# Attention on one core: each unit begins and ends with a maxima piece, with its two scores in the middle

### What is the reference?

```python
x = x + 0.5 * moe(layernorm(x), Wg, w1, w2)      # 8 experts, top 2, relu, d_ff 1024
x = x + attention(layernorm(x), Wq, Wk, Wv, Wo)
x = x + 0.5 * moe(layernorm(x), Wg, w1, w2)

def attention(x, Wq, Wk, Wv, Wo):
    q, k, v = rope(x @ Wq), rope(x @ Wk), x @ Wv          # k, v repeated for 4 query heads each
    scores = q @ k.T / sqrt(16) + slopes * minimum(pos_k - pos_q, 0)
    scores = where(pos_k > pos_q, -inf, scores)           # causal
    return softmax(scores) @ v @ Wo
```

### Which lines change?

In every unit the odd maxima piece is issued first, then both scores, then the even maxima piece. Before, the even score came first, then both maxima pieces, then the odd score. The order of the scores among themselves and that of the maxima pieces among themselves stay as they were, and so do all waits and buffers.

```diff
@@ -1399,11 +1399,12 @@
                         if x and r in SUMS_INSIDE:
                             v_round(n, r - 1)
 
-                        exp_unit(n, r, x, 0)
                         if m < GROUPS:
                             mx.max_unit(pe, m, r, x, 1)
+                        exp_unit(n, r, x, 0)
+                        exp_unit(n, r, x, 1)
+                        if m < GROUPS:
                             mx.max_unit(pe, m, r, x, 0)
-                        exp_unit(n, r, x, 1)
                     if r == TURN_HIGH and n:
                         turn_out(n - 1, 1)
                     if r == TURN_LOW:
```

### What did one profiled run look like?

The page is one execution under the profiler, slowest core; times in us unless marked ns, Lnnn a source line. Parts: engine busy times, 40 slices in busy tenths (PEclk is TensorE's granted clock), DMA queues, the critical chain, the costliest instruction groups (busy, mean ns, idle before and its releaser), DMA issues. The chain is left out here.

```text
span 953.6 us, 18103 instructions
## 1 busy us (share of the span) xinstructions
PE 844.0 (89%) x6604; PEld 708.8 (74%) x6604; DVE 544.1 (57%) x1281; ACT 478.1 (50%) x1057; POOL 248.1 (26%) x210
## 2 busy tenths in 40 slices
PE   6379999999994598899999999987379999999993
PEld 6269999999994476545555554377279999999993
DVE  6744565444640665888888885057744465444640
ACT  6134455444541341077777787837134455444540
POOL 0134334543313146000000000000135334553322
PEclk9999999999998686589999999986579999999997
DMA  9315444554313639522223000006315444554314
GB/s 322 124 51 133 122 94 88 137 133 125 78 21 65 189 90 241 104 48 53 53 53 102 3 3 2 1 1 223 134 51 138 123 105 92 116 137 126 77 17 116
DMA packets 61178, 92.76 MB, mean 97 GB/s; under 512 B 8376, under 2 KB 49976, under 8 KB 60152
## 3 DMA queue, kind: packets, MB, share of 16 engines
q1 hardware_dynamic: 45768, 71.12, 24.6%
q0 software_dynamic: 15360, 20.98, 13.3%
HBM read 68.62 MB, written 27.53 MB: 101 GB/s over the span
## 5 line engine op out<-in xcount | busy, mean ns | idle before, releaser
L1228 DVE TENSOR_REDUCE a_piecemax<-a_ring 128x1 f32<-128x512 f32 (+1 forms) x256 | 150.3, 647 | 14.4 <-PE a_ring L1187 7.4
L1447 ACT ACTIVATE a_probs<-bank 128x512 f32<-128x512 f32 (+1 forms) x256 | 128.6, 578 | 26.6 <-PE bank L1362 13.3
L1199 PE MATMUL a_ring<-kt,qt 50*128 50x512 f32 (+3 forms) x384 | 128.9, 450 | 3.2 <-DMA qt<-q_parts 2.5
L664 DVE SCALAR_TENSOR_TENSOR hlo_a<-up_a,hhi_a 128x320 fp32r<-128x320 f32 x128 | 62.9, 492 | 76.0 <-ACT hhi_a L508 73.0
L664 DVE SCALAR_TENSOR_TENSOR hlo_b<-up_b,hhi_b 128x320 fp32r<-128x320 f32 x128 | 62.9, 492 | 75.5 <-ACT hhi_b L508 72.5
L1362 PE MATMUL bank<-qt,kt 52*128 52x512 f32 (+1 forms) x256 | 101.3, 468 | 3.7 <-ACT a_probs L1447 1.7
L320 POOL DMA_INDIRECT accumulated<-ysb_a,row_out_a x40 | 62.9, 1572 | 129.8 <-ACT ysb_a L516 105.2
L320 POOL DMA_INDIRECT accumulated<-ysb_b,row_out_b x40 | 62.9, 1572 | 129.4 <-ACT ysb_b L516 105.3
L431 PE MATMUL down_a<-w2hi_a,hhi_a 128*128 128x256 f32 x320 | 92.2, 288 | 0.0
L431 PE MATMUL down_b<-w2hi_b,hhi_b 128*128 128x256 f32 x320 | 92.2, 288 | 0.0
L431 PE MATMUL down_a<-w2hi_a,hlo_a 128*128 128x256 f32 x320 | 90.5, 283 | 0.0
(11 more groups left out here) (274 smaller groups left out, 2099.2 us busy)
## 6 DMA issues: line engine op xcount, KB each, us to landing
w1raw_a<-in_L_ffn_w SPq DMA_DIRECT2D x8, 1024.0 KB, 6.6
w2raw_a<-in_L_ffn_w SPq DMA_DIRECT2D x8, 1024.0 KB, 5.3
w1raw_b<-in_L_ffn_w SPq DMA_DIRECT2D x8, 1024.0 KB, 6.6
w2raw_b<-in_L_ffn_w SPq DMA_DIRECT2D x8, 1024.0 KB, 5.3
qt<-q_parts SPq DMA_DIRECT2D x16, 256.0 KB, 5.1
X<-in_L_attn_x SPq DMA_DIRECT2D x4, 512.0 KB, 5.5
normalised<-xn_a SPq DMA_DIRECT2D x4, 512.0 KB, 12.1
X<-accumulated SPq DMA_DIRECT2D x4, 512.0 KB, 6.5
```

Of the source, the lines that this page charges most:

```text
L664: dve.scalar_tensor_tensor(hlo[:, f, a:a + HALFCAP], up[i % 4][:, 0:HALFCAP], 0.0, hhi[:, f, a:a + HALFCAP].bitcast(F32), ALU.max, ALU.sub ...
L1199: mm = pe.matmul(bank[:, at * w:(at + 1) * w], self.qt[lane:lane + MROWS, 2 * m + q, i * P:(i + 1) * P], self.kt[lane:lane + MROWS, m, k0: ...
L1228: dve.tensor_reduce(self.piecemax[:, par, p, i:i + 1, k0 // BANK], self.ring[use % len(self.ring)][:, 0:w], AX.X, ALU.max, negate=True).th ...
L1447: act.activation(to[:, p, par, :], score[k % SCORES][:, 0:w], ACT.Exp).then_inc(expd, 1)
```

### How fast was the old version?

| | |
|---|---|
| time, median of 3 runs | 951.27 us |
| the profiled execution's own time | 955.85 us |
| its span | 953.6 us |
| TensorE matmul busy (PE) | 844.0 us, 89% |
| VectorE busy (DVE) | 544.1 us, 57% |
| ScalarE busy (ACT) | 478.1 us, 50% |
| 450 to 475 us, inside attention: PE, DVE, ACT busy | 25.00, 21.62, 19.70 of 25 us |
| granted TensorE clock in that stretch | 1.00 |

### Faster or slower?

The edit cost 0.55% of the run time.

The changed kernel takes 957.79 us (median of 20 runs, 953.45 to 963.01) against 953.49 us for the kernel before (20 runs, 950.26 to 956.55). The ratio is 1.0055, with a 95% interval from 1.0039 to 1.0071: slower by 4.3 us.

The account below looks back on a forecast made before the run. The prediction took a loop through TensorE and ScalarE to set attention's pace; overlapped pieces at no cost and ring waits of at most 3.3 us summed to 0 to 3 us, likeliest near zero: 951.5 us, range 946 to 959.

Parts of the forecast that it names:

- the loop: In attention's rounds of two units, a cycle through TensorE and ScalarE said to set the pace; four exponentials take 2.06 us.
- no change: Whole kernel: the same time as before, the likeliest case, chance 0.58, with 951.5 us predicted.
- Its sum, 0 to 3 us: Attention: total predicted cost, from moved pieces fully overlapping scores (nothing) to all ring waits falling on first scores; likeliest near zero.
- The first score still comes right behind the sums, beside the same maxima piece: Attention rounds of two units: the first score keeps its place after the weighted sums and its paired maxima piece.
- The moved piece runs beside the fourth score and costs nothing: Attention rounds: the last maxima piece moves from 447.75 to 448.18 us, beside the fourth score; fully overlapped, it costs nothing.
- If all the ring wait fell on first scores it would cost 3.3 us: Attention: the ring wait now ahead of a first score, 3.3 us in 10 waits over the stage, taken as largest cost.
- The way to slower that was named: Rounds 4, 5 and 6 in seven groups: moved piece fails to overlap, 21 x 0.40 = 8.4 us, 959.7 us; slower's chance 0.24.

### Why the prediction missed the slowdown, though its range held it

**The main cause.** The kernel became slower by 0.55% (957.79 against 953.49 us), and most of that is a fall of TensorE's clock to 1.2 GHz in the last group of attention, whose code the change does not touch: 43.05 us instead of 38.95 from the last group's maxima step to the last reciprocal, 4.1 us. The smaller part is the loop itself, 1.4 us over six groups (163.35 against 161.93 us). The loop's extra time is also what brings the fall, since it moves the last group to another place in time, counted from the last rise of the clock. With the order of before and eight score matmuls issued twice, a delay of 1.8 us, the fall appeared and the kernel took 959.49 us; with the changed order and ten issued twice, a further delay of 2.0 us, the fall was gone from the trace and it took 954.81 us, a ratio to before of 1.0031, although it had 2.0 us more work than the changed kernel (957.39 and 957.79 us in two comparisons, ratios 1.0033 and 1.0055). None of its 12 executions had a mean granted clock of 0.919 or less, and 14 of the 20 of the changed kernel had.

**The forecast of 951.5 us and no change.** The range, 946 to 959 us, held the time; the likeliest case, no change, did not come about, as the interval of the ratio, 1.0039 to 1.0071, leaves it out. The forecast was 6.3 us short, and 2.2 us of that are the kernel before itself, 951.27 us in the three runs it was counted from and 953.49 in twenty. Its sum, 0 to 3 us with the likeliest near zero, had the loop's 1.4 us inside it by luck: the 3 us stood for waits of maxima pieces, not for the order behind the sums. It had no term for the clock, which the profile before showed at 1.00 through that stretch. So the range held the time without the mechanism.

**"The first score still comes right behind the sums, beside the same maxima piece."** Right as to the pairing, wrong as to the price. Behind the weighted sums TensorE starts both matmuls of a pair together, but the first score now counts as the second: from its start to its exponential it was 0.63 us instead of 0.59, and a group took 27.23 us instead of 26.99. This step failed, if by a few hundredths of a microsecond a round: in six groups ScalarE began 49 exponentials after an idle time, and they came 0.05 us later behind the start of their score on average, 0.66 us instead of 0.61; where such a place lies on the loop, this adds up. Putting the odd piece first and leaving the rest as before took 958.21 us, the whole loss; putting the even piece last and leaving the rest took 952.44 us, a ratio of 1.0001.

**"The moved piece runs beside the fourth score and costs nothing."** Right in the round that it was read from: the sums came 0.42 us behind that score instead of 0.43. Over the six groups of the trace the even piece moved alone added 0.7 us (162.64 against 161.93), somewhere else that was not found, and the two halves of the change do not simply add (0.7 and 1.5 us alone, 1.4 together). In these six groups TensorE's busy time fell by 2.4 us (161.75 to 159.37), as the piece no longer fills the wait of the fourth score, and the groups took 1.4 us longer. The busy time of the whole kernel (844.0 us before, 839.3 after) does not show this: a second trace of the kernel before has 838.0 us.

**"If all the ring wait fell on first scores it would cost 3.3 us."** The listed wait of maxima pieces for VectorE grew to 29.2 us in 45 waits, and that growth was not the price: the loop lost 1.4 us. The longest of these waits, 0.84 us each, are the time of the weighted sums, charged to whoever stands next in the queue.

**The way to slower that was named**, the moved piece stretching 21 rounds by 0.40 us to 959.7 us, is close to the measured 957.79 us only by chance: the round with the moved piece was not stretched.

**What stays open.** The fall came in the five traces in which the last group's maxima step lay 172.8 to 173.5 us behind the last rise of the clock, and not in the five where it lay at 171.5 to 172.6 or at 175.2. In all five the clock fell 194.5 to 194.6 us behind that rise, whatever the kernel: at 603.1 us after a rise at 408.6 in the changed kernel, at 606.4 after a rise at 411.8 with the order of before and eight doubled matmuls. So the moment stayed, and a delay changed the work that lay there. What in that work decides was not measured. Nor does every execution follow the traced one: among the 20 of the changed kernel 6 had a mean clock above 0.919.

### What carries over to other kernels?

In a pipeline whose loop goes through a queue, what counts behind a restart is who is issued first: put the instruction that another engine waits for ahead of its companion, even where the two seem to start together. A difference of 0.5% on one core can be the clock and not the work: before explaining it by the changed code, compare the granted clock stretch by stretch, in parts that the change does not touch as well. And to tell a matter of place in time from a matter of order, put in a delay of a microsecond or two: where it costs far more than its own time, or gives time back, it is the place.

### What did the runs show of the hardware?

Matmuls of the two row halves leave program order, by the starts that the trace records: before, a maxima piece starts at 452.51 us, 0.01 us behind a score at 452.50, although that score's two mask matmuls stand between them in the program and start only at 452.85.

The clock fell while TensorE was far from idle. In the changed kernel it was busy 2.00 of 2 us from 600 to 602 us and 1.47 of 2 from 602 to 604 us, where it was granted 0.78 on average and 0.50 after that; from 590 us to the fall at 603.1 its longest idle time was 0.53 us. The clock rose again at about 613 us in the same kind of work. In the kernel with the order of before and eight doubled matmuls the fall lasted from about 606 to 620 us. The Trainium skill (TensorE: Matmul & The Clock Gate, "Part 1: The HAM clock gate") lists the half clock, in its table of the two states, as that of an idle engine; by these rows an engine that was busy 1.47 of 2 us came to it too, and the rows decide here. The same section says that the window in which activity is watched runs freely and does not start anew with a kernel; with that agrees that the same instructions of the last group ran at 1.2 GHz in some executions and at 2.4 GHz in others, by a delay of about 2 us.

Work and time came apart: ten more matmuls, 2.0 us of work, left the changed kernel at 954.81 us, with 957.39 and 957.79 us without them, and eight more in the kernel before cost 6 us where their own time was 1.8 us.
